# Lambda convolution: value statistics in two halves, E low parts of the first pair on GpSimd, another order up to the fourth pair, the last block stored in steps

## The diff under test

The value statistics of the last two images, the power on GpSimd and the affine step are made for four of the eight columns at a time. The four E low parts of pair 0 move from VectorE to GpSimd. ScalarE takes over two normalisations (columns 2 and 3), and the high parts and exponentials stand in other places. On TensorE the last key maximum is turned and spread between the first column steps, the second lambda half stands after two of four column steps, the content spread and the query averages come one step earlier, and the four banks of the plain pairs go a, d, c, b. GpSimd takes the queries' power ahead of the E sums, and VectorE evacuates `head` of pair 3 after one low part instead of after four. The last block of four pairs is stored as three pairs and then one, and its last add is one instruction of 128 rows.

```diff
-            sp.wait_ge(v_var_ready, 1)
+            sp.wait_ge(v_var_ready, 2)
...
-            for a in range(A):
-                sp.wait_ge(res_added, PAIRS - 1 + a + 1)
-                store_res(BLOCKS - 1, quadrants=[a])
-            sp.wait_ge(res_stored, BLOCKS * 16 * A)
+            sp.wait_ge(res_added, PAIRS - 1)
+            store_res(BLOCKS - 1, 0, BN - 2 * TN)
+            sp.wait_ge(res_added, PAIRS)
+            store_res(BLOCKS - 1, BN - 2 * TN, BN)
+            sp.wait_ge(res_stored, (BLOCKS + 1) * 16 * A)
...
+            def values_rstd(half):
+                js = slice(half * MJ, half * MJ + MJ)
+                pool.wait_ge(v_var_ready, half + 1)
+                pool.tensor_tensor(v_rstd[:, js], v_var[:, js], minus_half[:, js], ALU.pow).then_inc(v_rstd_ready, 1)
+
+            def first_lo(n):
+                pool.wait_ge(e_hi_ready, n + 1 if n < 3 else NP)
+                pool.tensor_tensor(e_lo[:, FIRST_SLOTS[0][n]], first_block(n, 0), e_hi[:, FIRST_SLOTS[0][n]].bitcast(f32),
+                                   ALU.subtract).then_inc(e_lo_ready, 1 if n < 3 else 4)
...
             shift_keys(1)
+            first_lo(0)
+            first_lo(1)
             sum_keys(1)
             shift_keys(2)
-            values_rstd()
-            pool.wait_ge(v_affine, 1)
+            first_lo(2)
+            first_lo(3)
+            values_rstd(0)
+            values_rstd(1)
+            pool.wait_ge(keys_shifted, A)
             sum_keys(2)
             sum_keys(3)
-            pool.wait_ge(content_ready, 1)
+            queries_rstd()
             e_sums(PLAIN, PLAIN % 2, 64, first=True)
-            queries_rstd()
...
-                    if (a, i) == (3, 6):
+                    if (a, i) == (3, 5):
                         exp_keys(1)
-                    if i > 1 and i % 2 == 0 and a == A - 1:
-                        first_hi(0, i // 2 - 1)
+                    if a == A - 1 and i in (1, 3):
+                        first_hi(0, i // 2)
+            first_hi(0, 2)
+            first_hi(0, 3)
             read_proj(B - 1, A - 1, G - 1, (A - 1) % QS)
-            first_hi(0, 3)
             exp_keys(2)
             act.wait_ge(v_affine, 1)
             for j in range(MJ):
                 values_hi(j)
-                if j == 1:
-                    exp_keys(3)
+            normalise(3)
+            normalise(2)
+            exp_keys(3)
+            act.wait_ge(v_affine, 2)
             act.wait_ge(q_stored[1], 16)
             act.wait_ge(q_stats_done, 2)
-            for j in range(MJ, J):
+            values_hi(4)
+            for j in range(5, J):
                 values_hi(j)
-                normalise(j)
+                normalise(j - 1)
+            normalise(J - 1)
...
             value_stats(A - 1, A - 1, range(G - 2))
-            for n in range(2):
-                first_lo(0, n)
-            link(value_stats(A - 1, A, range(G - 2, G)))
-            for j in range(J):
-                ins = nc.vector.bn_aggr(v_mv[:, j], v_stats[:, j].rearrange("p a s -> p (a s)"))
-            link(ins)
-            nc.vector.tensor_scalar(v_var[:], v_mv[:, :, 1], EPS, None, ALU.add).then_inc(v_var_ready, 1)
+            for half in range(2):
+                js = range(half * MJ, half * MJ + MJ)
+                link(value_stats(A - 1, A, range(G - 2, G), js))
+                for j in js:
+                    ins = nc.vector.bn_aggr(v_mv[:, j], v_stats[:, j].rearrange("p a s -> p (a s)"))
+                link(ins)
+                nc.vector.tensor_scalar(v_var[:, js.start:js.stop], v_mv[:, js.start:js.stop, 1], EPS, None, ALU.add
+                                        ).then_inc(v_var_ready, 1)
+            dve.wait_ge(params_loaded, 16 * (2 + 2 * TN))
+            for half in range(2):
+                js = slice(half * MJ, half * MJ + MJ)
+                dve.wait_ge(v_rstd_ready, half + 1)
+                link(nc.vector.tensor_tensor(v_scale[:, js], v_rstd[:, js], gam_v[:, js], ALU.mult))
+                link(nc.vector.tensor_tensor(v_tmp[:, js], v_mv[:, js, 0], v_scale[:, js], ALU.mult))
+                nc.vector.tensor_tensor(v_shift[:, js], bet_v[:, js], v_tmp[:, js], ALU.subtract).then_inc(v_affine, 1)
...
             keys_max(A - 1)
-            dve.wait_ge(v_rstd_ready, 1)
-            dve.wait_ge(params_loaded, 16 * (2 + 2 * TN))
-            link(nc.vector.tensor_tensor(v_scale[:], v_rstd[:], gam_v[:], ALU.mult))
-            link(nc.vector.tensor_tensor(v_tmp[:], v_mv[:, :, 0], v_scale[:], ALU.mult))
-            nc.vector.tensor_tensor(v_shift[:], bet_v[:], v_tmp[:], ALU.subtract).then_inc(v_affine, 1)
+            normalise(0)
             keys_top(A - 1)
+            normalise(1)
...
-            first_lo(0, 2)
-            first_lo(0, 3)
-            dve.wait_ge(v_affine, 1)
-            for j in range(MJ):
-                dve.wait_ge(v_hi_ready, j + 1)
-                nc.vector.tensor_scalar(v_nat[:, j], v_nat[:, j], v_scale[:, j:j + 1], v_shift[:, j:j + 1],
-                                        ALU.mult, ALU.add).then_inc(v_normed, 1)
-            some_query_stats(2, range(8, KD)).then_inc(q_stats_done, 1)
-            dve.wait_ge(v_normed, MJ)
+            some_query_stats(2, range(12, KD)).then_inc(q_stats_done, 1)
+            some_query_stats(A - 1, range(0, 4))
+            dve.wait_ge(v_normed, 2)
+            dve.wait_ge(v_normed_act, 2)
...
-            for n in range(3, NP - 1):
-                split_lo(PLAIN, n, PLAIN % 2)
+            split_lo(PLAIN, 3, PLAIN % 2)
+            evacuate_head(PLAIN)
+            split_lo(PLAIN, 4, PLAIN % 2)
+            split_lo(PLAIN, 5, PLAIN % 2)
...
-            add_out(PAIRS - 1, new_block=False, each=True)
+            add_out(PAIRS - 1, new_block=False)
...
-            turn_key_max(A - 1, B)
-            spread_key_top(A - 1)
...
-                pe.wait_ge(evacuated, p * NP + EVACUATED_BEFORE[i])
+                pe.wait_ge(evacuated, p * NP + (EVACUATED_BEFORE[i] if i or not first else 4 - NP))
...
             for j in range(MJ):
                 pe.wait_ge(v_hi_ready, j + 1)
                 plain_sums(0, j, (0, 1))
+                if j == 0:
+                    turn_key_max(A - 1, B)
+                if j == 1:
+                    spread_key_top(A - 1)
             lambda_half(0)
             pe.wait_ge(e_lo_ready, NP)
             for j in range(MJ, J):
                 pe.wait_ge(v_hi_ready, j + 1)
                 plain_sums(0, j, (0, 1))
-            lambda_half(1)
+                if j == MJ + 1:
+                    lambda_half(1)
             sum_lambdas()
...
-                if j == J - 2:
+                if j == J - 3:
                     spread_content()
...
+                    if p == 1 and j == MJ - 2:
+                        average_queries()
```

More of the change, by code:

```diff
@@ L311, in load_res, with store_res @@
                                  x_q[:, a * G * NH:(a + 1) * G * NH, bass.ds(at, BN)]).then_inc(res_loaded, 16)
[L313 to L317, removed]
+            def store_res(blk, begin=0, end=BN):
+                at, col = held(blk * BN + begin), held((blk % 2) * BN + begin)
+                for a in range(A):
+                    sp.dma_start(out_q[:, a * G * NH:(a + 1) * G * NH, bass.ds(at, end - begin)],
+                                 res[a * V:(a + 1) * V, :, bass.ds(col, end - begin)]).then_inc(res_stored, 16)
             def store_q(a):
@@ L441, in sum_keys @@
                 pool.tensor_tensor(of_a, level[:, 0], level[:, 1], ALU.add).then_inc(exp_summed, 1)
-            def values_rstd():
-                pool.wait_ge(v_var_ready, 1)
-                pool.tensor_tensor(v_rstd[:], v_var[:], minus_half[:, 0:J], ALU.pow).then_inc(v_rstd_ready, 1)
+            def values_rstd(half):
[6 more added lines that the diff above has]
+                                   ALU.subtract).then_inc(e_lo_ready, 1 if n < 3 else 4)
             def queries_rstd():
@@ L684, in gn_finish, with value_stats @@
                                         AX.X, ALU.add).then_inc(gn_read, 1)
-            def value_stats(a, at, images=range(G)):
+            def value_stats(a, at, images=range(G), js=range(J)):
                 dve.wait_ge(values_read, 8 * a + images.stop)
-                for j in range(J):
+                for j in js:
                     of_a = v_nat[:, j].rearrange("p (g a v) -> p g a v", a=A, v=V)[:, images.start:images.stop, a]
@@ L704, in first_lo @@
             def first_lo(p, n):
+                if (p, n) == (1, 0):
+                    dve.wait_ge(e_lo_ready, NP)
                 dve.wait_ge(e_hi_ready, p * NP + (n + 1 if n < 3 else NP))
@@ L775, in _ @@
             some_query_stats(1, range(10, KD)).then_inc(q_stats_done, 1)
+            some_query_stats(2, range(0, 4))
             keys_top(2)
-            some_query_stats(2, range(0, 2))
+            some_query_stats(2, range(4, 6))
             copy_key_top(2)
-            some_query_stats(2, range(2, 8))
+            some_query_stats(2, range(6, 12))
```

(60 more changed lines are left out.)

## The computation

```python
xf = gn(x).reshape(b, n, d)                      # b=32, d=128, n=32*32; gn: group norm, 32 groups
keys = xf @ Wk.T                                 # k_dim=16
softmax_keys = softmax(keys, axis=1)
values = bn(xf @ Wv.T, gamma_v, beta_v, axes=(0, 2), ch_shape=(1, -1, 1))      # one scale per position m
queries = (xf @ Wq.T).reshape(b, n, k_dim, h).transpose(0, 2, 1, 3)             # h=4
queries = bn(queries, gamma_q, beta_q, axes=(0, 2, 3), ch_shape=(1, -1, 1, 1))  # one scale per k
content_lambda = einsum('bmk,bmv->bkv', softmax_keys, values)                   # v=32
position_lambdas = einsum('nmk,bmv->bnkv', E, values)                           # E: 1024 x 1024 x 16
content_output = einsum('bknh,bkv->bhvn', queries, content_lambda)
position_output = einsum('bknh,bnkv->bhvn', queries, position_lambdas)
out = x + (content_output + position_output).reshape(b, d, 32, 32)
```

## The kernel as it stood

| what | us |
|---|---|
| median of 3 runs (1463.50 to 1466.25) | 1465.71 |
| profiled execution, its own time | 1464.14 |
| its span | 1462.2 |
| TensorE busy (share of span) | 1427.0 (98%) |
| VectorE / ScalarE / GpSimd busy | 858.4 (59%) / 749.8 (51%) / 411.9 (28%) |
| 105 to 110 us: TensorE busy, granted clock | 0.69 of 5.00, 0.79 |
| 110 to 115 us: TensorE busy, granted clock | 0.47 of 5.00, 0.50 |
| 115 to 120 us: TensorE busy, granted clock | 5.00 of 5.00, 0.68 |
| 120 to 125 us: TensorE busy, granted clock | 5.00 of 5.00, 1.00 |
| 120 to 130 us: VectorE busy | 10.00 of 10.00 |
| 130 to 140 us: VectorE busy | 9.97 of 10.00 |
| GpSimd idle before its key sum at 102.24 | 6.27 |
| last four adds to `res`, 32 rows each, from 1453.95 | 2.84 |

### One profiled run, no edit

How to read it: one execution, slowest core, us unless ns; L and a number is a source line. 1 busy time by engine, 2 the same in 40 slices (tenths; PEclk the granted TensorE clock), 3 DMA queues, 4 the chain that set the end, 5 groups by cost and what they waited for, 6 DMA issues and landing times.

```text
span 1462.2 us, 36054 instructions
## 1 busy us (share of the span) xinstructions
PE 1427.0 (98%) x14551; PEld 1188.8 (81%) x14551; DVE 858.4 (59%) x1222; ACT 749.8 (51%) x1102; POOL 411.9 (28%) x355
## 2 busy tenths in 40 slices
PE   6988999999999999999999999999999999999997
PEld 6987778888888888888888888888888888888886
DVE  7999655555555555555555555555555555555553
ACT  4774455545554555555555455545554455445542
POOL 6662122222122222222122222222122221222220
PEclk9998999999999999999999999999999999999999
DMA  8743513415252243425252243424252333424221
GB/s 285 278 160 74 109 44 94 94 44 114 65 121 66 65 86 93 93 52 106 65 121 65 66 84 93 93 60 98 65 122 65 74 78 91 93 68 90 65 57 29
DMA packets 338457, 134.64 MB, mean 92 GB/s; under 512 B 202640, under 2 KB 333824, under 8 KB 337920
## 3 DMA queue, kind: packets, MB, share of 16 engines
q1 hardware_dynamic: 338432, 134.31, 38.1%
HBM read 109.12 MB, written 25.17 MB: 92 GB/s over the span
## 4 chain that ended last, share of the span: by engine, by line
PE 87%; DVE 1%; DMA 1%; ACT 0%; POOL 0%; SPq 0%; issue 0%; DVEq 0%; POOLq 0%; ACTq 0%
PE ps_a L1119 80%; PE ps_b L1135 5%; PE ps_a L1103 2%; DMA e_nat<-in_L_conv_E 1%; ACT q_diag L610 0%; SPq L300 0%; DVE e_lo L706 0%; DVE e_lo L701 0%; DVE res L833 0%; POOL e_nat L467 0%; POOL s_buf L456 0%; POOL s_buf L458 0%; ACT e_hi L551 0%; POOL e_nat L460 0%; DVE lam_diag L847 0%
## 5 line engine op out<-in xcount | busy, mean ns | idle before, releaser
L1119 PE MATMUL ps_a<-v_hi,e_hi 128*128 128x512 f32 x1708 | 670.4, 392 | 2.1 <-DVE e_lo L701 1.9
L1119 PE MATMUL ps_a<-v_hi,e_lo 128*128 128x512 f32 x1708 | 664.7, 389 | 0.0
L610 ACT ACTIVATE q_diag<-q_blk,q_shift_n,q_scale_n 128x256 f32<-128x256 f32 x512 | 410.7, 867 | 45.2 <-PE ps_b L1135 41.6
L551 ACT ACTIVATE e_hi<-e_nat 128x512 fp32r<-128x512 f32 x305 | 192.8, 633 | 441.1 <-PE ps_a L1119 436.5
L1119 PE MATMUL ps_a<-b_lo,e_hi 128*128 128x512 f32 x976 | 379.6, 389 | 0.0
L1119 PEld LDWEIGHTS ps_a<-v_hi,e_hi 128*128 128x128 f32 x1708 | 320.5, 188 | 69.9 <-DVE e_lo L701 2.0
L1119 PEld LDWEIGHTS ps_a<-v_hi,e_lo 128*128 128x128 f32 x1708 | 320.7, 188 | 64.8
L467 POOL TENSOR_TENSOR e_nat<-e_nat,s_buf 128x512 f32<-128x512 f32 x61 | 79.7, 1307 | 929.5 <-DVE e_lo L701 929.5
L788 DVE TENSOR_TENSOR pos<-ps_a,content 128x512 f32<-128x512 f32 x183 | 126.6, 692 | 296.6 <-PE ps_a L1119 296.6
L701 DVE TENSOR_TENSOR e_lo<-e_nat,e_hi 128x512 fp32r<-128x512 f32 x305 | 289.9, 951 | 3.6 <-ACT e_hi L551 3.3
L1119 PE MATMUL ps_a<-t_lo,e_hi 128*128 128x512 f32 x732 | 285.4, 390 | 0.0
(11 more groups left out here) (125 smaller groups left out, 870.8 us busy)
## 6 DMA issues: line engine op xcount, KB each, us to landing
e_nat<-in_L_conv_E SPq DMA_DIRECT2D x128, 512.0 KB, 4.9
res<-in_x SPq DMA_DIRECT2D x64, 256.0 KB, 5.9
out_dram<-res SPq DMA_DIRECT2D x64, 256.0 KB, 4.8
x_main<-in_x SPq DMA_DIRECT2D x24, 512.0 KB, 4.7
q_dram<-q_nat SPq DMA_DIRECT2D x4, 2048.0 KB, 8.3
q_blk<-q_dram SPq DMA_DIRECT2D x32, 256.0 KB, 3.0
x_more<-in_x SPq DMA_DIRECT2D x8, 512.0 KB, 9.4
gam_q<-in_L_conv_gamma_q SPq DMA_DIRECT2D x8, 0.1 KB, 8.3
```

Source lines behind the costliest of these rows:

```text
L551: nc.scalar.activation(e_hi[:, i], e_source(i, slot), ACT.Copy).then_inc(e_hi_ready, 1)
L610: ins = nc.scalar.activation(to[:, n], of, ACT.Identity, bias=q_shift_n[:, n:n + 1], scale=q_scale_n[:, n:n + 1])
L1119: ins = nc.tensor.matmul(BANK_OF[i], e[:, i, j].rearrange("p n k -> p (n k)"), v[:, j], start=(STARTS[i] and j == 0 and n == 0), stop=(STO ...
```

## Measured

The kernel now needs 0.58% less time.

The changed kernel takes 1455.69 us (median of 5 runs, 1455.48 to 1456.94). The kernel before, run beside it, takes 1463.90 us (median of 5, 1463.50 to 1466.25; its first three runs alone had given 1465.71). The ratio is 0.9942, with a 95% interval of 0.9931 to 0.9953: 8.2 us faster by the medians.

The account below looks back on a forecast made before the run. TensorE, busy 98% of the span, was taken to set the steady loop's time, unchanged. Gains of 3.0 + 1.0 + 1.9 + 0.3 = 6.2 us gave 1459.5 us, with 1456.5 to 1463.5 holding it 8 times in 10.

Parts of the forecast that it names:

- The chain to the first value sum: Start, before TensorE's first value sum at 115.42 us: sum 3.5 to 4.3 us earlier, 3.0 us of gain kept.
- The loss behind it: Behind the first value sum: about 1 us of new waiting for the content spread, which comes one step earlier.
- The first query: TensorE's wait of 1.0 us for the first query diagonal goes, since averages and the GpSimd power come earlier.
- The fourth pair: TensorE's wait of 1.9 us at the fourth pair, for the head's evacuation behind three low parts, goes entirely.
- The tail: End of kernel: four issues still take 3.41 us behind the same sum, so the smaller last store brings about 0.3 us.
- The rival that was feared: GpSimd, slowed beside VectorE, delivers the first scale some 3 us later: 1469 us; slower by over 0.2% had 0.06.

## Review

### Why the prediction missed, point by point

**Where the time went.** Of the 8.7 us by which the profiled spans differ, 3.4 us were gained from 98 us, where TensorE turns the last key maximum but one, to the second pair of tiles, 1.0 at the first query, 1.1 between the first query and the fourth and 2.8 behind the last query; 0.6 was there before any edited code, and 0.15 was lost in the loop, which differs by more than that between traces of the same code. The main cause is two moves that take work out of the way of the first pair: the value statistics, power and affine step made by halves, and the E low parts taken off VectorE. With both undone the kernel took 1459.99 us instead of 1455.69, and the stretch from 98 us to the second pair took 52.90 us instead of 49.21, against 52.64 in the kernel before. The second cause is the last store: with the tail alone put back the kernel took 1458.91 us.

**The chain to the first value sum.** The prediction saw the first sum 3.5 to 4.3 us earlier and kept 3.0 us of it behind VectorE's chain. The trace has it 4.8 us earlier, with the 0.6 us of the start taken off, and 3.4 us kept. The term was nearly right in size. The reason given for the low parts was half right: their 3.46 us ahead of the last statistics were long because GpSimd shifted keys beside them. Put back on VectorE, in the new order, the same two take 1.27 us. The traces show why: ScalarE makes some of the key exponentials one image earlier, so GpSimd begins the key sum that waited for them near 98.3 us instead of 102.24, and its shift is over before the low parts start. This brings the first sum forward even with both main moves undone (14.56 us behind the mark at 98 us instead of 17.41), but nothing of it was left at the second pair. No run tested it alone. Statistics and power by halves carried more (1457.95 us with them in one piece) than the place of the low parts (1457.18 us with them on VectorE).

**The loss behind it.** Of the 4.8 us at the first sum 1.4 were gone at the second pair. About 1 us of new waiting for the content spread was forecast, and 0.9 was measured. All waits of TensorE between the first sum and the second pair came to 1.8 us instead of 1.0. Its clock rose 3.3 us behind the first sum instead of 2.7 (by the mean clocks of 2 us windows, 0.68 and 0.96), worth some 0.3 us by my estimate: half of the difference, as the lower clock is half the higher. The rest, some 0.4 us, was not taken apart; the turning and spreading of the last key maximum, which had stood ahead of the first sum, now fall into this stretch.

**What VectorE did there.** It must subtract the spread key maximum before its long work on the values, and it came to that no earlier than before. This is the kernel before:

```profile
115.80 1.22 DVE L891 TENSOR_TENSOR keys<-keys,ps_b 128x1024 f32<-128x1024 f32 x1 [0.95 <-PE ps_b L1023]
118.15 4.63 DVE L899 TENSOR_SCALAR v_nat<-v_nat,v_scale,v_shift 128x1024 f32<-128x1024 f32 x4
```

and this the changed kernel:

```profile
113.76 0.29 DVE L747 TENSOR_REDUCE key_top<-ps_b 128x1 f32<-128x128 f32 x1 [1.84 <-PE ps_b L1044]
115.82 1.22 DVE L920 TENSOR_TENSOR keys<-keys,ps_b 128x1024 f32<-128x1024 f32 x1 [0.72 <-PE ps_b L1049]
```

TensorE turned the key maximum only behind its first column step, at the lower clock, and VectorE waited 1.84 us for it. VectorE was done earlier because less work stood behind the subtraction: the two low parts (1.29 us) and the four normalisations (4.63 us) were gone from there. Part of that was lost again, as GpSimd's last key sums ran beside VectorE's long subtractions:

```profile
119.94 3.13 POOL L439 TENSOR_TENSOR level<-keys 128x512 f32<-128x512 f32 x1
121.86 3.37 DVE L930 TENSOR_TENSOR v_hi<-v_nat,v_hi 128x2048 fp32r<-128x2048 f32 x1
123.15 2.68 POOL L440 TENSOR_TENSOR level<-level 128x256 f32<-128x256 f32 x1
125.15 2.82 DVE L934 TENSOR_TENSOR b_lo<-v_nat,v_hi 128x2048 fp32r<-128x2048 f32 x1
```

The same instructions took 2.27 us each on VectorE before the change, and 2.28 us each with the low parts back on VectorE, where the second of these sums is recorded with 9.38 us instead. This part is read from the traces; no run took the key sums away, and none left the key maximum where it was.

**The first query.** The wait of 1.0 us for its diagonal was forecast to go, and it went: from the second pair to that query 19.87 us instead of 20.85. No run tested this step alone, so which of the earlier averages and the earlier power did it stays open.

**The fourth pair.** The prediction named the right cause, the head's evacuation behind the low parts (there were four, it said three), but counted the whole wait of 1.9 us. VectorE has the same work in any order: with the head first, two low parts beside GpSimd's sums delay the next evacuation, and TensorE waits 1.0 us for that. With the head late again, the stretch from the third query to the fourth took 22.88 us instead of 21.80. From the first query to the fourth it was 52.99 us, as in the kernel before (53.00), against 51.89 in the changed one. Net 1.1 us, not 1.9.

**The tail, the step that failed.** The prediction said that the four issues still take 3.41 us in a row, so that a smaller last store brings only 0.3 us. It brought 2.8 us in the trace: from the last query to the end 6.8 us instead of 9.6. With the tail alone put back this stretch took 9.3 us, so 2.4 us are the edit's, and 0.3 stand open. The issues' time was taken for a constant of the four instructions, but it went down to 2.18 us with a quarter of the bytes, and what follows the last issue from 4.1 to 2.6 us. With a single add but the whole block stored behind it, the issues took 3.41 us again, the DMA engines were 92 to 97% busy at about 200 GB/s, the stretch was 9.3 us again, and the kernel took 1458.41 us. So the bytes left to store behind the last sum set the end, not the count of instructions and not the four adds of 32 rows. This term is out by 2.5 us; the fourth pair's went 0.8 us the other way. The forecast also stood on a time before of 1465.71 us, which five runs made 1463.90: of the 3.8 us between 1459.5 and 1455.69, 1.8 come from there and 2.0 from the gain, 8.2 us instead of 6.2. With the tail at 2.8 us the forecast would have been 1457.0 us, and the measured 1455.69 us lies 1.3 us below that, less than the 3 us that the range left on this side.

**The rival that was feared.** GpSimd, with four low parts ahead of the power, was to deliver the first scale late, for 1469 us. Its low parts ended at 106.61 us, the first variance was ready at 106.63, and the power began at 106.72. It cost next to nothing (the variance instruction beside them took 0.35 us, the next one 0.17), with no time to spare.

### What to carry to other kernels

At the end of a kernel look at how busy the DMA engines are behind the last computation: when they are full, the bytes still to be stored are the time, and what can leave earlier should. A long instruction is not always long work: look at what another engine does beside it, as that decides whether to move it or its neighbour. An engine that starts earlier has not yet gained: look at the next mark that all engines must reach, as here 2.85 us at the first value sum were gone at the second pair. And a wait that is removed by reordering one busy engine is gained only less the wait that the engine's next customer then has.

### What the runs showed of the hardware

The same code ran 1 us apart by when TensorE's clock rose. These are the stretches of 112 to 116 us (us of PE, PEld, DVE, ACT and POOL, then the granted clock, DMA share and GB/s) of the changed kernel:

```profile
112.00:114.00 2.00, 2.00 (x8) 1.56 (x7) 0.24 (x1) 1.97 (x3) 0.00 (x0) 0.68 0.65 104
114.00:116.00 2.00, 2.00 (x11) 1.69 (x10) 1.25 (x4) 1.69 (x2) 0.00 (x0) 1.00 1.01 159
```

and of the kernel in which only the tail was put back:

```profile
112.00:114.00 2.00, 2.00 (x6) 1.51 (x6) 0.09 (x1) 1.97 (x3) 0.00 (x0) 0.50 0.72 115
114.00:116.00 2.00, 2.00 (x7) 1.53 (x7) 1.21 (x3) 1.57 (x2) 0.00 (x0) 0.63 0.93 147
```

Both began the first value sum within 0.12 us of each other (110.03 and 109.91), yet the second stayed at 1.2 GHz some 2.2 us longer (by the mean clocks, 0.68 and 0.63, of the windows in which it rose) and began the second pair at 147.57 instead of 146.65. A single trace of this kernel is uncertain by that much, and so are the sizes of 1 us and less above.

Stores of 64-byte rows ran at 96 to 119 GB/s, those of 256-byte rows at about 200: a quarter of the bytes took half the time. The Trainium skill, "DMA: Bandwidth & Descriptors", section "Why small descriptors are slow (HBM only)", puts a fixed overhead on each packet, heavier the smaller the packet; the two rates agree with it in kind.

Beside VectorE's long subtractions a GpSimd addition over 256 elements of each partition, 0.73 us elsewhere, took 2.68 us in the changed kernel. In both kernels with the low parts back on VectorE it was recorded with 9.38 us, here in the one with the halves kept:

```profile
122.92 9.38 POOL L440 TENSOR_TENSOR level<-level 128x256 f32<-128x256 f32 x1
```
